# A new unit order for the routing part, the residual addition on VectorE, earlier tile loads, expert numbers in packed words, and a new order of the tail's additions

## The diff under test

It has five parts.
1. PLAN is in a new order. In chunks 1 to 3, the transposes of the chunk before now stand between the two halves of proj, hilo beside the second half, gate before heads and norm, logits between the first and the second hid, rank between the second and the third. In chunk 3, xs(2,1) stands ahead of gate and hilo behind it.
2. The unit x1 of chunks 1 to 3 is done by DVE, through the branch that only chunk 0 used.
3. SP issues the load of tile s+3 before it waits for the results of tile s.
4. DVE packs eight expert numbers, three bits each, into one word (three words for 23 tiles), and PE loads a word every eight tiles and takes each number by a shift and a mask.
5. In the tail PE does `add_routed(1)` ahead of `shared_down(2)`, and from then on `shared_down(c)` and `add_routed(c)` in turn.

The SBUF padding and the list of constants change to fit. The diff without that:

```diff
-PLAN = [("proj", 1, 0), ("proj", 1, 1), ("tr", 0, 0), ("tr", 0, 1), ("hilo", 0), ("gate", 0),
...
-        ("tr", 1, 0), ("tr", 1, 1), ("norm", 2, 1), ("x1", 2), ("heads", 3), ("hilo", 1), ("gate", 1),
-        ("logits", 1), ("route", 1), ("norm", 2, 3), ("norm", 2, 4), ("root", 2, 1), ("hid", 1, 0),
-        ("rank", 1), ("pos", 1), ("xs", 1, 0), ("norm", 2, 5), ("proj", 3, 0), ("proj", 3, 1),
...
-        ("rank", 2), ("pos", 2), ("xs", 2, 0), ("hid", 2, 1), ("hid", 2, 2), ("tr", 3, 0),
-        ("tr", 3, 1), ("hilo", 3), ("gate", 3), ("logits", 3), ("route", 3), ("xs", 2, 1),
-        ("hid", 3, 0), ("rank", 3), ("count",), ("pos", 3), ("table",), ("xs", 3, 0), ("hid", 3, 1),
-        ("xs", 3, 1), ("hid", 3, 2), ("experts",)]
+PACKED = 8
+WORDS = -(-TILES // PACKED)
+PLAN = [("proj", 1, 0), ("tr", 0, 0), ("tr", 0, 1), ("hilo", 0), ("proj", 1, 1), ("gate", 0),
+        ("heads", 2), ("norm", 1, 0), ("root", 1, 0), ("hid", 0, 0), ("norm", 1, 1), ("logits", 0),
+        ("x1", 1), ("norm", 1, 3), ("norm", 1, 4), ("root", 1, 1), ("route", 0), ("hid", 0, 1),
+        ("norm", 1, 5), ("rank", 0), ("pos", 0), ("xs", 0, 0), ("hid", 0, 2), ("proj", 2, 0),
+        ("tr", 1, 0), ("tr", 1, 1), ("xs", 0, 1), ("hilo", 1), ("proj", 2, 1), ("gate", 1),
+        ("heads", 3), ("norm", 2, 0), ("root", 2, 0), ("hid", 1, 0), ("norm", 2, 1), ("logits", 1),
...
+        ("rank", 2), ("pos", 2), ("xs", 2, 0), ("hid", 2, 2), ("tr", 3, 0), ("tr", 3, 1),
+        ("xs", 2, 1), ("gate", 3), ("hilo", 3), ("logits", 3), ("route", 3), ("hid", 3, 0),
+        ("rank", 3), ("count",), ("pos", 3), ("table",), ("xs", 3, 0), ("hid", 3, 1), ("xs", 3, 1),
+        ("hid", 3, 2), ("experts",)]
@@ SP, expert part
             for s in range(TILES):
+                if s + 3 < TILES:
+                    tile_in(s + 3)
                 sp.wait_ge(e_act, s + 1)
                 sp.wait_ge(e_dve, s + 1)
                 sp.dma_start(ro_d[TS * s:TS * (s + 1), :].rearrange("(h p) n -> p h n", p=P),
                              ro[:, s % 2, :, :]).then_inc(ro_out[s % 2], 16)
-                if s + 3 < TILES:
-                    tile_in(s + 3)
@@ POOL, walk through PLAN
-                elif u[0] == "x1":
-
-                    wait_alone(pool, c_y1, u[1] + 1)
-                    wait_alone(pool, c_x, 16 * (u[1] + 1))
-                    for t in range(TT):
-                        last = pool.tensor_tensor(x_c[:, t, :], y_c[u[1] % 3][:, t, :], x_c[:, t, :],
-                                                  ALU.add)
-                    last.then_inc(c_x1, 1)
@@ DVE, norm(c, 2) and walk through PLAN
-                    dve.wait_ge(c_x, 16)
-                    dve.wait_ge(c_y1, 1)
+                    dve.wait_ge(c_x, 16 * (c + 1))
+                    dve.wait_ge(c_y1, c + 1)
...
+                elif u[0] == "x1":
+                    norm(u[1], 2)
@@ DVE, table
-                dve.tensor_reduce(expert_f[:, :], past[:, :, :], AXIS.X, ALU.add)
+                dve.memset(expert_f[:, TILES:], 0.0)
+                dve.tensor_reduce(expert_f[:, 0:TILES], past[:, :, :], AXIS.X, ALU.add)
...
-                dve.tensor_scalar(tab_e[:, :], expert_f[:, :], float(E - 1), None, ALU.min)
...
-                dve.scalar_tensor_tensor(
-                    out=tab_r[:, :], in0=expert_f[:, :], scalar=float(REGION), in1=row_f[:, :],
-                    op0=ALU.mult, op1=ALU.add).then_inc(tab_done, 1)
+                cc.link(dve, dve.scalar_tensor_tensor(
+                    out=tab_r[:, :], in0=expert_f[:, 0:TILES], scalar=float(REGION), in1=row_f[:, :],
+                    op0=ALU.mult, op1=ALU.add))
+
+                cc.link(dve, dve.scalar_tensor_tensor(
+                    out=weighed[:, :, :], in0=expert_f[:, :].rearrange("p (w j) -> p w j", w=WORDS),
+                    scalar=float(E - 1), in1=eights.to_broadcast([P, WORDS, PACKED]), op0=ALU.min,
+                    op1=ALU.mult))
+                cc.link(dve, dve.tensor_reduce(held_f[:, 0:WORDS], weighed[:, :, :], AXIS.X, ALU.add))
+                dve.tensor_copy(tab_e[:, :], held_f[:, 0:WORDS]).then_inc(tab_done, 1)
@@ PE, experts
-                e = expert_number(0)
                 for s in range(TILES):
+                    if s % PACKED == 0:
+                        word = pe.value_load(tab_e[0:1, s // PACKED:s // PACKED + 1], min_val=0,
+                                             max_val=E ** PACKED - 1)
+                    e = (word >> (3 * (s % PACKED))) & (E - 1)
...
-                        if m == 1 and s + 1 < TILES:
-                            following = expert_number(s + 1)
@@ PE, tail
-            shared_down(0)
-            shared_down(1)
-            for c in range(CHUNKS):
+            for c in range(2):
+                shared_down(c)
+            for c in range(2):
                 add_routed(c)
-                if c + 2 < CHUNKS:
-                    shared_down(c + 2)
+            for c in range(2, CHUNKS):
+                shared_down(c)
+                add_routed(c)
```

More of the change, by code:

```diff
@@ L62, in listed @@
     return np.concatenate([e, TS + REGION * e, np.tile(TS * n, E),
-                           (n[None, :] <= e[:, None]).reshape(-1), np.arange(TILES)]).astype(np.float32)
+                           (n[None, :] <= e[:, None]).reshape(-1), np.arange(TILES),
+                           E ** np.arange(PACKED)]).astype(np.float32)
 def constants():
@@ L179 @@
 ROWS = E * REGION + TS
-LISTED = 8 + E + 64 + 64 + TILES
-PLAN = [("proj", 1, 0), ("proj", 1, 1), ("tr", 0, 0), ("tr", 0, 1), ("hilo", 0), ("gate", 0),
-        ("logits", 0), ("norm", 1, 0), ("root", 1, 0), ("route", 0), ("norm", 1, 1), ("x1", 1),
-        ("hid", 0, 0), ("rank", 0), ("pos", 0), ("heads", 2), ("xs", 0, 0), ("norm", 1, 3),
-        ("norm", 1, 4), ("root", 1, 1), ("norm", 1, 5), ("hid", 0, 1), ("xs", 0, 1),
-        ("proj", 2, 0), ("proj", 2, 1), ("hid", 0, 2), ("norm", 2, 0), ("root", 2, 0),
-        ("tr", 1, 0), ("tr", 1, 1), ("norm", 2, 1), ("x1", 2), ("heads", 3), ("hilo", 1), ("gate", 1),
-        ("logits", 1), ("route", 1), ("norm", 2, 3), ("norm", 2, 4), ("root", 2, 1), ("hid", 1, 0),
-        ("rank", 1), ("pos", 1), ("xs", 1, 0), ("norm", 2, 5), ("proj", 3, 0), ("proj", 3, 1),
-        ("xs", 1, 1), ("norm", 3, 0), ("root", 3, 0), ("hid", 1, 1), ("norm", 3, 1), ("x1", 3),
-        ("hid", 1, 2), ("norm", 3, 3), ("norm", 3, 4), ("root", 3, 1), ("tr", 2, 0), ("tr", 2, 1),
-        ("norm", 3, 5), ("hilo", 2), ("gate", 2), ("logits", 2), ("route", 2), ("hid", 2, 0),
-        ("rank", 2), ("pos", 2), ("xs", 2, 0), ("hid", 2, 1), ("hid", 2, 2), ("tr", 3, 0),
-        ("tr", 3, 1), ("hilo", 3), ("gate", 3), ("logits", 3), ("route", 3), ("xs", 2, 1),
-        ("hid", 3, 0), ("rank", 3), ("count",), ("pos", 3), ("table",), ("xs", 3, 0), ("hid", 3, 1),
-        ("xs", 3, 1), ("hid", 3, 2), ("experts",)]
@@ new lines @@
+PACKED = 8
+WORDS = -(-TILES // PACKED)
+LISTED = 8 + E + 64 + 64 + TILES + PACKED
+PLAN = [("proj", 1, 0), ("tr", 0, 0), ("tr", 0, 1), ("hilo", 0), ("proj", 1, 1), ("gate", 0),
[4 more added lines that the diff above has]
+        ("heads", 3), ("norm", 2, 0), ("root", 2, 0), ("hid", 1, 0), ("norm", 2, 1), ("logits", 1),
+        ("x1", 2), ("norm", 2, 3), ("norm", 2, 4), ("root", 2, 1), ("route", 1), ("hid", 1, 1),
+        ("norm", 2, 5), ("rank", 1), ("pos", 1), ("xs", 1, 0), ("hid", 1, 2), ("proj", 3, 0),
+        ("tr", 2, 0), ("tr", 2, 1), ("xs", 1, 1), ("hilo", 2), ("proj", 3, 1), ("gate", 2),
+        ("norm", 3, 0), ("root", 3, 0), ("hid", 2, 0), ("norm", 3, 1), ("logits", 2), ("x1", 3),
+        ("norm", 3, 3), ("norm", 3, 4), ("root", 3, 1), ("route", 2), ("hid", 2, 1), ("norm", 3, 5),
+        ("rank", 2), ("pos", 2), ("xs", 2, 0), ("hid", 2, 2), ("tr", 3, 0), ("tr", 3, 1),
+        ("xs", 2, 1), ("gate", 3), ("hilo", 3), ("logits", 3), ("route", 3), ("hid", 3, 0),
+        ("rank", 3), ("count",), ("pos", 3), ("table",), ("xs", 3, 0), ("hid", 3, 1), ("xs", 3, 1),
+        ("hid", 3, 2), ("experts",)]
@@ L353, in build @@
             scaled = place(a, "scaled", [P, TILES, E], F32)
-            expert_f = place(a, "expert_f", [P, TILES], F32)
+            expert_f = place(a, "expert_f", [P, WORDS * PACKED], F32)
             start_f = place(a, "start_f", [P, TILES], F32)
@@ L357, in build @@
             row_f = place(a, "row_f", [P, TILES], F32)
-            tab_e = place(a, "tab_e", [P, TILES], I32)
+            weighed = place(a, "weighed", [P, WORDS, PACKED], F32)
+            tab_e = place(a, "tab_e", [P, WORDS], I32)
             tab_r = place(a, "tab_r", [P, TILES], I32)
@@ L369, in build @@
             ring = [place(a, "ring0", [P, D], BF16)]
-            place(a, "to_hole", [P, 256], F32)
+            place(a, "to_hole", [P, 240], F32)
             wp_c = place(a, "wp_c", [P, DC, D], F32)
@@ L383, in build @@
             s2_raw = place(a, "s2_raw", [P, MT, D], F32)
-            place(a, "past_lists", [P, 2400], F32)
+            place(a, "past_lists", [P, 2456], F32)
```

(3 more changed lines are left out.)

4 lines of the change are left out of this document (1 added, 3 removed).

## The computation

```python
x = x + layernorm(attention(layernorm(x)))        # 16 heads of 32, ALiBi bias, causal, then w_proj
# and then x = x + layernorm(ffn(layernorm(x))) with ffn:
scores = sigmoid(xt @ gate_w.T)                   # 2048 tokens, 8 experts
_, sel = top_k(scores + expert_bias, 2)
top_scores = take_along_axis(scores, sel, axis=1)
# the 2*2048 picks sorted by expert; each row is its token times its score
routed_in = xt[tok_idx] * scores_sorted[:, None]
# per expert e, in bf16: (silu(r @ w1[e].T) * (r @ w3[e].T)) @ w2[e].T, hidden width 352
routed_out = grouped_swiglu(routed_in, w1, w2, w3, num_tokens_per_expert)
shared = silu(xt @ sw1.T) * (xt @ sw3.T) @ sw2.T  # float32
out = shared.at[tok_idx].add(routed_out)
```

## Where the time went without the edit

| what | us |
|---|---|
| median of 3 runs (954.51 to 962.02) | 958.21 |
| the profiled execution | 963.0 |
| its span, first to last instruction | 961.2 |
| PE busy | 818.2 |
| DVE busy | 468.8 |
| ACT busy | 389.5 |
| POOL busy | 251.3 |

### One profiled run, no edit

One profiled execution on the slowest core, in us unless ns is written; L12 is line 12 of the kernel. 1 busy time (PEld: TensorE's weight loads), 2 busy tenths in 40 slices (PEclk: granted clock), 3 DMA queues, 4 the chain that ended last, 5 costly groups with the idle time before them and its releaser, 6 DMA issues. The chain is left out here.

```text
span 961.2 us, 15473 instructions
## 1 busy us (share of the span) xinstructions
PE 818.2 (85%) x4660; PEld 495.7 (52%) x4674; DVE 468.8 (49%) x1146; ACT 389.5 (41%) x713; POOL 251.3 (26%) x214
## 2 busy tenths in 40 slices
PE   4999999499999999999999988687788587788783
PEld 3877877244444444444444334445466455565561
DVE  6553448365555565656552245437434245233246
ACT  5122121156565656565646283334356232233101
POOL 4600023232222222223231120627423300000660
PEclk9999999699999999999999999797978899999977
DMA  9999884715252525252542135343122258843363
GB/s 284 263 283 274 311 209 165 182 29 135 46 132 49 137 60 130 63 130 63 129 121 77 74 100 172 127 136 131 68 98 93 65 132 211 197 135 79 104 215 140
DMA packets 108877, 133.34 MB, mean 139 GB/s; under 512 B 51920, under 2 KB 70992, under 8 KB 107792
## 3 DMA queue, kind: packets, MB, share of 16 engines
q1 hardware_dynamic: 93088, 112.87, 41.4%
q0 software_dynamic: 15728, 19.73, 9.3%
HBM read 84.53 MB, written 50.59 MB: 141 GB/s over the span
## 5 line engine op out<-in xcount | busy, mean ns | idle before, releaser
L979 ACT ACTIVATE probs<-ps,key_bias 128x512 f32<-128x512 f32 (+3 forms) x384 | 201.4, 577 | 165.2 <-PE ps L1628 114.4
L1168 DVE CUSTOM_DVE_ANT_0 ps<-ps,alibi 128x1024 f32<-128x1024 f32 (+7 forms) x256 | 191.0, 779 | 150.9 <-PE ps L1559 146.9
L825 POOL TENSOR_SCALAR alibi<-rel_b,slp 128x1024 f32<-128x1024 f32 x32 | 91.1, 2848 | 319.9 <-DVE rowmax L1168 229.5
L1645 PE MATMUL ps<-probs,v_st 128*32 128x512 f32 (+3 forms) x768 | 166.7, 509 | 0.0
L1645 PE MATMUL ps<-probs,ones 128*32 128x512 f32 (+3 forms) x768 | 166.7, 509 | 0.0
L1559 PE MATMUL ps<-k_st,q_st 96*128 96x512 f32 (+3 forms) x384 | 114.6, 389 | 22.5 <-DVE rowmax L1168 13.7
L1625 PE MATMUL ps<-q_st,k_st 98*128 98x512 f32 (+3 forms) x384 | 126.9, 396 | 7.4 <-ACT probs L979 3.6
L1559 PEld LDWEIGHTS ps<-k_st,q_st 96*128 96x128 f32 x384 | 63.9, 193 | 115.3 <-DVE rowmax L1168 83.2
L1768 PE MATMUL ps<-xsT,w13r 128*128 128x256 bf16 (+1 forms) x552 | 78.1, 292 | 31.0 <-DMA xsT<-rows_by_expert 23.5
L1625 PEld LDWEIGHTS ps<-q_st,k_st 98*128 98x128 f32 x384 | 72.5, 197 | 45.9 <-ACT probs L979 33.2
L1768 PEld LDWEIGHTS ps<-xsT,w13r 128*128 (+1 forms) x552 | 59.4, 108 | 54.7 <-issue 41.6
(11 more groups left out here) (179 smaller groups left out, 1187.4 us busy)
## 6 DMA issues: line engine op xcount, KB each, us to landing
qk_split<-qk_out SPq DMA_DIRECT2D x32, 512.0 KB, 8.3
q_st<-qk_split SPq DMA_DIRECT2D x48, 256.0 KB, 4.4
k_st<-qk_split SPq DMA_DIRECT2D x48, 256.0 KB, 6.2
results_by_tile<-ro SPq DMA_DIRECT2D x23, 256.0 KB, 2.1
w13r<-in_w POOLq DMA_DIRECT2D x16, 352.0 KB, 33.4
x_a<-in_x SPq DMA_DIRECT2D x4, 1024.0 KB, 8.3
v_rows<-v_out SPq DMA_DIRECT2D x16, 256.0 KB, 3.9
v_st<-v_rows SPq DMA_DIRECT2D x16, 256.0 KB, 6.7
```

The costliest lines, as they stand in the source:

```text
L825: pool.tensor_scalar(alibi[h % 2][:, :], rel_b[:, :], slp[par][:, h:h + 1], None, ALU.mult).then_inc(b_alibi, 1)
L979: act.activation(probs[:, v % 3, e, 0:width], ps[:, score_bank(v, e), 0:width], ACT.Exp, bias=key_bias[par][:, 2 * pair + e, j - 4 * qc + ...
L1168: dve.tensor_tensor_reduce(scores, scores, alibi[h % 2][:, S - width:S], 1.0, -3e38, ALU.add, ALU.max, rowmax[:, h, i:i + 1]).then_inc(b_m ...
L1645: last = pe.matmul(ps[row:row + HD, 6 + g % 2, q0 - CH * qc:CH], lhsT, probs[:, v % 3, e, 0:width], start=j == 0, stop=j == 4 * qc + 3, ti ...
```

## On the chip

Run time went down by 4.9%.

The kernel before takes 958.35 us in the median of 4 runs beside the changed one, the changed kernel 911.17 us (907.88 to 916.84, 4 runs). The ratio is **0.951 (95% interval 0.945 to 0.957)**. A second comparison with more runs gave 913.82 against 960.99 us, 0.950 (0.947 to 0.953). The forecast was 911 us.

A forecast was written before the change was run, and what follows sets the result against it. PE was taken as the longest list in routing, idling for ACT's copies and late tile loads. Routing 15, experts 22 and tail 10 made 47 us off 963.0: 916, less 0.5% for the median, 911; range 894 to 929.

The forecast's parts named there:

- wait ahead of gate: Routing: PE's 14.3 us wait for ACT's copies of the transposed tokens would fall under 3 us in all.
- a new wait ahead of rank: Routing: PE would wait 4.2 us for DVE's chain ahead of rank, three times, with a lower clock behind each.
- The tail idles ahead of add_routed 1: Tail: PE would idle 5 to 7 us for the gather of add_routed 1, and not ahead of shared_down 3.
- Routing, 15 forecast: Routing part, 182.9 us before: 15 us won, bounds 9 and 21.
- Chunk 3 and the table: End of routing: chunk 3's transposes to rank take 17.8 us, a loss of 2.1; the packed expert-number table costs 0.8.
- I take 2.5 off: Routing: 2.5 us deducted for POOL's head multiplications and low parts falling on DVE's normalising and x1.
- POOL blocks DVE: Rival, routing: head pairs up to 3.1 us meet normalising or x1; routing wins 6, total 920 us; chance 0.08.
- Experts, 22 forecast: Expert part: 22 us won, 109 against 131, bounds 12 and 30, with 23 tiles at 4.3 us making 99.
- first cold tile: Expert part: 1.5 us added for the first tile running cold.
- DVE's row arithmetic: Expert part: 4 us added for this DVE work in tiles 4 to 9 falling on the faster pace.
- crowded loads: Expert part: 2 us added because three loads of shared_hidden are packed into less time.
- Tail, 10 forecast: Tail, 70.9 us before: 10 us won, bounds 6 and 13, with shared_down 2 running cold at 11.1 us.

The follow-up runs named there:

- p_loads: The kernel before with only the load of tile s+3 put ahead of the waits for the store of tile s: 942.45 us, ratio 0.979.
- v_norm_x1: The changed kernel with the first normalising and x1 of chunks 1 to 3 ahead of the first hid on DVE's list: 891.83 us, ratio 0.929.
- u_numbers: The changed kernel with the packed words undone, PE reading expert numbers one by one as before: 920.71 us, ratio 0.957.
- v_norm: The changed kernel with only the first normalising of chunks 1 to 3 ahead of the first hid on DVE's list: 905.96 us, ratio 0.944.
- a_again: The changed kernel measured once more without an edit, beside the kernel before: 913.82 us, ratio 0.950.

## Review

### Why the prediction was right, and where it was not

**What was right.** The places and their signs. The wait ahead of gate went, a new wait ahead of rank came, three times, on DVE's chain. The tile loads were late mostly by order and not by bandwidth: of 14.4 us of such waits 9.8 are gone, and 12.1 in p_loads. The shift and mask are computed once a tile. The tail idles ahead of add_routed 1 and nowhere behind. The parts alone gave routing 11.8 us, loads and words 23.2, tail 11.4.

**Routing, 15 forecast and 11 measured.** The mechanism was right, and the term for collisions was too small. The cycle, counted from the end E of proj's second half:

| step | forecast | measured, first cycle |
|---|---|---|
| E | 592.4 | 593.2 |
| g_c starts | E+6.8 | E+7.4 |
| normalising ends | E+9.6 | E+12.1 |
| x1 ends | E+12.2 | E+14.7 |
| both written, rank | E+17.7 | E+20.4 |
| wait ahead of rank | 4.2 | 6.70 |
| rank to the next E | 24.05 | 22.7 |

The last transposes start at 708.2, where 701.7 was worked out. Of these 6.5 us, 0.8 come from the first E. The normalising beside POOL's work costs 1.96, 1.94 and 0.99, together 4.9. The chain from E to rank is longer by another 2.7 over the three cycles: 1.0 is var_c beside POOL's second pair (0.46 and 0.84 for 0.17), and most of the rest stands ahead of g_c, which starts at E+7.4 and not at E+6.8. So collisions cost 5.9, where 2.5 had been taken off for all of them. The PE units behind rank took 1.9 less than priced, in part as hid 2 runs at the lower clock only for its first 7, 9 and 13 matmuls (7.0 us in the first cycle, 7.7 forecast). Chunk 3 and the table were right: 17.45 us for 17.8, and +0.5 for +0.8.

The step that failed is "I take 2.5 off". The rival "POOL blocks DVE" named the mechanism and priced it at 3.1 us twice in each of two chunks; the rows show two collisions in each of these chunks, 2.0 on the normalising and 0.3 or 0.7 on var_c, which nobody had named, and one of 1.0 in chunk 3. 5.9 us lie between the 2.5 and the 12, nearer to the forecast's side. Had I asked in which unit DVE is idle while its next one is ready, the table would also have shown the cheap cure: v_norm_x1 wins 20 us by the order alone.

The Trainium skill (SBUF — State Buffer, "Who interferes with whom") was cited for instructions with two SBUF inputs. The same section lists tensor_scalar among those that can enter a mode which takes the shared ports, and says that the later one blocks in full. The normalising is one, with a single tensor input, and it is the one that was hit: 1.92 us became 3.88 beside a pair that took 3.03 in place of 2.49. Blocking in full would make the two take 1.92+2.49 = 4.4 us from the first start to the last end; the rows show 3.9 (601.38 to 605.26). So the page's list agrees with the trace, and "fully" is a little more than these rows show; var_c, which ended with POOL's pair both times, fits it.

**Experts, 22 forecast and 28.5 measured.** 109 us were summed, 102.6 came. The tile was priced at 4.3 us, 99 for 23, with 4.1 as its lower bound; 4.3 is what it takes with the numbers one by one (4.36 in u_numbers), and the words bring it to 3.92, under that bound, 90.2 for 23. These are 8.8 of the 109. The last results (2.5 for 2.4) and the first cold tile (1.5) came as priced. The 4 us for DVE's row arithmetic have nothing to answer them, as no wait of PE for DVE's gr is in the changed profile. The waits between 780 and 820 us, which the prediction ruled out above 1 us, are the 2 us for "crowded loads", at over twice the size: 4.6 of waiting and 2.3 in the slower products behind the four waits. About 1.4 is spread over the other tiles. Alone, the loads carry 20.2 us of the term and the words 3.0.

**Tail, 10 forecast and 11.9 measured.** shared_down 2 took 9.8 us (877.34 to 887.17) in place of the cold 11.1. It starts at the lower clock behind the wait (0.62 from 877.3 to 880.3), and is at full pace after five matmuls.

**The sum.** 4 us too much, 6.5 too little and 1.9 too little leave 4.6 us on the profiled pair; the forecast took 0.5% off the profiled time of both kernels, the changed one's profile stood at its median, and that hides it. The agreement of 911 with 911.17 is luck to this extent, and says less than the three terms do. All the same each was inside its bounds.

### What to carry over

Before a wait is priced, look at what the engine that causes it does in its own idle time ahead of it: here DVE stood 3.6 us beside work that was ready, and two units put there won 20 us, more than the whole new order had. An operation moved from one engine to another also leaves a queue, and what it had to wait behind there may be worth more than its duration (7 us of lateness against 2.4 of pace). And a saving in front of a late load shows only when the load is on time: the words alone won 3 us and made PE wait 6 us longer for its tiles; with the loads on time each tile is 0.4 us shorter.

### What the runs showed of the hardware

- Normalising (four tensor_scalar instructions of 128x512 f32 in SBUF) takes 1.92 us alone and 3.86 to 3.88 beside a pair of POOL's tensor_tensor; x1 (two SBUF inputs) 2.50 alone and 4.69 beside one. POOL's pair, 2.49 alone, loses 0.3 to 0.8 us. I had not expected it of the one with a single tensor input. Small ones are held up as well: var_c (128x4) 0.46 and 0.84 for 0.17, hot and both (128x64 and 128x32, in v_norm) 1.23 and 1.18 for 0.23 and 0.19. The statistics (BATCH_NORM_STATS2 of 128x512) take 2.47 beside a pair as without one.
- POOL took 4.92 us for the x1 addition that DVE does in 2.50, with DVE idle beside it, and 6.29 with DVE busy.
- A shift and a mask on PE's queue cost 36 ns each and are done once a tile; w13r's addresses, which use the number, keep one register instruction of 46 ns each.
- With shared_hidden's loads in bursts the DMA engines show a share of 1.07 in the stretch from 775 to 800 us, and PE waits up to 3.3 us for a tile's transposing load (a_again, at 804.71). With the same bytes issued one DMA a tile, and x1's loads moved to later tiles, 1.1 us of waiting behind the first tile is left.
- Behind waits of 0.4 to 1.8 us the next 24 products took 3.3 to 3.4 us at a granted clock of 1.00; behind 2.9 and 3.3 us they took 4.5 at 0.62 and 0.60; without a wait 2.8.
